# Threshold trials: fewer operations on ACT, slope and bend worked out ahead on GpSimd

## The diff under test

ACT keeps, for each trial, the Sign of the count and one operation that gives the new threshold as side x slope + ahead. GpSimd works out `slope` and `ahead` for the next trial (`foresee`), after ACT has set the threshold and while it counts; the nine bends of a tile are worked out once, in `set_range`. ACT waits for GpSimd (`foreseen`) and GpSimd for ACT (`moved`) once in each trial. The calls of `foresee` stand in GpSimd's order at the place of the count in the plan. The other hunks, left out, declare the columns and semaphores and drop one constant.

```diff
@@ -559,6 +559,8 @@
             return row[:, c[0]:c[0] + n]
 
         rank = columns(1)
+        quarters = sb("quarters", [P, TRIALS + 1], FP32)
+        bends = sb("bends", [P, TRIALS + 1], FP32)
         is_rank = sb("is_rank", [P, RANKS], FP32)
         picked = sb("picked", [P, 2, RANKS], FP32)
         last2 = columns(2)
...
@@ -569,12 +571,12 @@
         sides = columns(3)
         f = columns(2)
         exceeds = columns(2)
-        terms = columns(3)
-        curve = columns(2)
-        v = columns(1)
-        side = columns(1)
-        at = columns(1)
-        last_half = columns(1)
+        terms = columns(4)
+        scaled = columns(1)
+        side = columns(2)
+        slope = columns(1)
+        half_slope = columns(1)
+        ahead = columns(1)
         minus_t = columns(1)
         zero_bias = columns(1)
         relu = sb("relu", [P, 4, GW], FP32)
...
@@ -890,14 +892,36 @@
                 def set_range(u):
 
                     n = st.width(u)
+                    gap = (n + 1 / 3) * STEP
                     pool.wait_ge(counted, COUNTS * (nth(u) - 1) + 3)
                     link(pool.tensor_scalar(exceeds[:], sides[:, 0:2], most(n), None, ALU.is_gt))
-                    link(pool.tensor_tensor(terms[:, 0:1], exceeds[:, 0:1], exceeds[:, 1:2], ALU.subtract))
-                    link(pool.tensor_scalar(curve[:, 1:2], terms[:, 0:1], (n + 1 / 3) * STEP, None, ALU.mult))
                     link(pool.tensor_tensor(terms[:, 1:2], exceeds[:, 0:1], exceeds[:, 1:2], ALU.add))
                     link(pool.tensor_scalar(terms[:, 2:3], sides[:, 2:3], -SPREAD / min(n - P, MEAN_OF), None, ALU.mult))
-                    link(pool.tensor_scalar(curve[:, 0:1], terms[:, 1:2], -1.0, terms[:, 2:3], ALU.add, ALU.mult))
-                    pool.tensor_scalar(v[:, 0:1], exceeds[:, 0:1], 0.5, None, ALU.subtract).then_inc(ranged, 1)
+                    link(pool.tensor_scalar(terms[:, 3:4], terms[:, 1:2], -1.0, terms[:, 2:3], ALU.add, ALU.mult))
+                    link(pool.tensor_scalar(bends[:], quarters[:], terms[:, 3:4], None, ALU.mult))
+                    link(pool.tensor_tensor(terms[:, 0:1], exceeds[:, 0:1], exceeds[:, 1:2], ALU.subtract))
+                    pool.tensor_scalar(minus_t[:], terms[:, 0:1], -0.5 * gap, bends[:, 0:1], ALU.mult, ALU.add).then_inc(ranged, 1)
+                    pool.wait_ge(ranged, nth(u))
+                    link(pool.tensor_tensor(ahead[:], minus_t[:], bends[:, 1:2], ALU.add))
+                    link(pool.tensor_scalar(scaled[:], terms[:, 0:1], 0.25 * gap, None, ALU.mult))
+                    link(pool.tensor_scalar(terms[:, 1:2], terms[:, 1:2], -1.0, None, ALU.add))
+                    link(pool.tensor_scalar(slope[:], bends[:, 0:1], terms[:, 1:2], scaled[:, 0:1], ALU.mult, ALU.add))
+                    pool.tensor_scalar(half_slope[:], slope[:], 0.5, None, ALU.mult).then_inc(foreseen, 1)
+
+                def foresee(u, k):
+
+                    c = TRIALS * (nth(u) - 1) + k
+                    pool.wait_ge(moved, c)
+                    pool.wait_ge(foreseen, c)
+                    if k < TRIALS - 1:
+                        link(pool.tensor_tensor(ahead[:], minus_t[:], bends[:, k + 1:k + 2], ALU.add))
+                    link(pool.tensor_scalar(slope[:], side[:, k % 2:k % 2 + 1], bends[:, k:k + 1], half_slope[:, 0:1], ALU.mult, ALU.add))
+                    if k < TRIALS - 2:
+                        pool.tensor_scalar(half_slope[:], slope[:], 0.5, None, ALU.mult).then_inc(foreseen, 1)
+                    elif k == TRIALS - 2:
+                        pool.tensor_scalar(half_slope[:], slope[:], 0.5, bends[:, TRIALS:], ALU.mult, ALU.add).then_inc(foreseen, 1)
+                    else:
+                        pool.tensor_tensor(ahead[:], minus_t[:], slope[:], ALU.add).then_inc(foreseen, 1)
 
                 def sum_heads(u, k, hp):
...
@@ -926,6 +950,9 @@
                             pool.affine_select(out=own, in_=own, compare_op=ALU.is_ge, fill=CAUSAL,
                                                base=0, pattern=[[-1, P]], channel_multiplier=1).then_inc(causal_done, 1)
 
+                for k in range(TRIALS + 1):
+                    pool.memset(quarters[:, k:k + 1], (2 if k == TRIALS else 1) * 0.25 ** (k + 1)).then_inc(quarters_set, 1)
+                pool.wait_ge(quarters_set, TRIALS + 1)
                 for e in st.dots(0) + st.dots(1):
                     sum_heads(*e)
                 for u in range(NTB):
...
@@ -934,6 +961,8 @@
                             sum_heads(u + 2, *e[1:])
                         elif e == ("c", 2):
                             set_range(u + 1)
+                        elif e[0] == "c" and 4 <= e[1] < COUNTS - 1:
+                            foresee(u + 1, e[1] - 3)
 
             @block.scalar
             def _(act):
...
@@ -990,13 +1019,12 @@
 
                     if k == 0:
                         act.wait_ge(ranged, nth(u))
-                    else:
-                        link(act.activation(side[:], f[:, u % 2:u % 2 + 1], ACT.Sign, bias=minus_most[:, st.tile(u):st.tile(u) + 1]))
-                        link(act.activation(v[:], side[:], ACT.Identity, bias=v[:, 0:1], scale=0.5 ** (k + 1)))
-                    if k == TRIALS:
-                        link(act.activation(v[:], v[:], ACT.Identity, bias=last_half[:, 0:1]))
-                    link(act.activation(at[:], v[:], ACT.Identity, bias=curve[:, 1:2], scale=curve[:, 0:1]))
-                    link(act.activation(minus_t[:], at[:], ACT.Identity, scale=v[:, 0:1]))
+                        return
+                    c = TRIALS * (nth(u) - 1) + k
+                    link(act.activation(side[:, k % 2:k % 2 + 1], f[:, u % 2:u % 2 + 1], ACT.Sign, bias=minus_most[:, st.tile(u):st.tile(u) + 1]))
+                    act.wait_ge(foreseen, c)
+                    act.activation(minus_t[:], side[:, k % 2:k % 2 + 1], ACT.Identity, bias=ahead[:, 0:1], scale=slope[:, 0:1]).then_inc(moved, 1)
+                    act.wait_ge(moved, c)
 
                 def count(u, k):
```

More of the change, by code:

```diff
@@ L552, in attention @@
         best = sb("best", [P, 16], FP32)
-        small = iter(range(24))
-        row = sb("small", [P, 24], FP32)
+        small = iter(range(28))
+        row = sb("small", [P, 28], FP32)
         def columns(n):
@@ L610, in attention @@
         counted, ranged, pool_chain = sem("counted"), sem("ranged"), sem("pool_chain")
+        moved, foreseen, quarters_set = sem("moved"), sem("foreseen"), sem("quarters_set")
         act_chain = sem("act_chain")
@@ L845, in _ @@
                 dve.memset(zero_bias[:], ZERO).then_inc(consts_set, 1)
-                dve.memset(last_half[:], 0.5 ** (TRIALS + 1)).then_inc(consts_set, 1)
                 for e in st.dots(0) + st.dots(1):
@@ L1006, in count @@
                         act.wait_ge(causal_done, nth(u))
-                        act.wait_ge(consts_set, 3)
+                        act.wait_ge(consts_set, 2)
                     if k == COUNTS - 1 and u >= 1:
```

## The computation

```python
dots = jnp.einsum('bthd,bsd->bths', qi, ki)
idx_scores = (jax.nn.relu(dots) * wi[:, :, :, None]).sum(axis=2)
masked_scores = jnp.where(causal[None], -jnp.inf, idx_scores)
_, top_idx = jax.lax.top_k(masked_scores, K)            # K = 128
allow = jnp.zeros((b, s, s), dtype=bool).at[..., top_idx].set(True)
scores = jnp.where(allow[:, None], q_k / sqrt(DK), -jnp.inf)
out = softmax(scores) @ v                                # 16 heads
```

## Where the time went without the edit

| what | value |
|---|---|
| median of 3 runs | 2313.41 us |
| profiled execution, its own time | 2306.53 us |
| span of the profile | 2304.8 us |
| PE busy | 1842.9 us (80%) |
| ACT busy | 1543.0 us (67%) |
| DVE busy | 1393.7 us (60%) |
| POOL (GpSimd) busy | 595.8 us (26%) |
| PE / ACT / POOL busy from 300 to 400 us | 70.37 / 82.80 / 38.22 us |
| PE / ACT / POOL busy from 700 to 800 us | 85.61 / 76.23 / 38.80 us |
| ACT's exponentials (line 948) waiting for PE's scores | 352.8 us, 260 times |
| one count on ACT (line 1023), mean | 1255 ns, 240 of them and 30 of the last form |

### One profiled run, no edit

One profiled execution on the slowest core, in us unless ns is written; L12 is line 12 of the kernel. 1 busy time (PEld: TensorE's weight loads), 2 busy tenths in 40 slices (PEclk: granted clock), 3 DMA queues, 4 the chain that ended last, 5 costly groups with the idle time before them and its releaser, 6 DMA issues. The chain is left out here.

```text
span 2304.8 us, 28202 instructions
## 1 busy us (share of the span) xinstructions
PE 1842.9 (80%) x9164; PEld 695.2 (30%) x9164; DVE 1393.7 (60%) x3177; ACT 1543.0 (67%) x2880; POOL 595.8 (26%) x739
## 2 busy tenths in 40 slices
PE   7993467787878887878886777777887889967997
PEld 4661112232223222322222222222222233323333
DVE  6652677867886878512335887788787830006445
ACT  3442888877777886467885887787788546635442
POOL 5662343533343320001112533343430000000000
PEclk9996567889899999989997888998999999988998
DMA  3559420030002000332206021002000000011002
GB/s 123 164 121 157 48 43 3 4 51 3 3 8 42 1 24 1 47 40 26 32 12 112 6 28 25 3 3 28 22 1 1 1 20 1 1 41 53 0 0 73
DMA packets 79270, 78.86 MB, mean 34 GB/s; under 512 B 7905, under 2 KB 75105, under 8 KB 78993
## 3 DMA queue, kind: packets, MB, share of 16 engines
q1 hardware_dynamic: 79120, 77.04, 17.6%
HBM read 47.87 MB, written 28.57 MB: 33 GB/s over the span
## 5 line engine op out<-in xcount | busy, mean ns | idle before, releaser
L806 DVE CUSTOM_DVE_ANT_0 work<-ring,work 128x1024 bf16<-128x1024 f32 (+7 forms) x768 | 670.6, 909 | 280.3 <-PE ring L1150 273.7
L948 ACT ACTIVATE prob<-ring 128x1024 f32<-128x1024 f32 (+3 forms) x640 | 555.1, 890 | 354.0 <-PE ring L1079 352.8
L1078 PE MATMUL ring<-Q,K 99*128 99x512 bf16 (+3 forms) x1280 | 465.5, 372 | 84.8 <-ACT prob L948 42.8
L1150 PE MATMUL ring<-K,Q 96*128 96x512 bf16 (+3 forms) x1264 | 365.3, 380 | 149.6 <-DVE mx L806 45.5
L1079 PE MATMUL ring<-maskT,hide 128*128 128x512 fp8e4 (+3 forms) x1280 | 462.3, 369 | 0.0
L915 POOL TENSOR_TENSOR sc<-sc,relu 128x512 f32<-128x512 f32 (+3 forms) x234 | 262.7, 1123 | 571.2 <-DVE relu L795 345.8
L1094 PE MATMUL pO<-prob,V 128*32 128x512 f32 (+3 forms) x2560 | 317.1, 570 | 19.0 <-ACT prob L948 18.9
L1023 ACT ACTIVATE unread<-sc,small 128x256 fp8e4<-128x256 f32 (+14 forms) x240 | 301.2, 1255 | 7.8
L1150 PEld LDWEIGHTS ring<-K,Q 96*128 96x128 bf16 x1264 | 92.2, 100 | 487.7 <-DVE mx L806 183.9
L1078 PEld LDWEIGHTS ring<-Q,K 99*128 99x128 bf16 x1280 | 130.4, 102 | 351.4 <-ACT prob L948 139.6
L1068 PE MATMUL ring<-kiT,qi_t 64*128 64x512 f32 (+3 forms) x624 | 174.9, 641 | 50.0 <-DMA qi_t<-qi_scratch 26.2
(11 more groups left out here) (159 smaller groups left out, 2169.8 us busy)
## 6 DMA issues: line engine op xcount, KB each, us to landing
qk_parts<-stage SPq DMA_DIRECT2D x16, 768.0 KB, 7.4
K<-qk_parts SPq DMA_DIRECT2D x48, 256.0 KB, 10.8
Q<-qk_parts SPq DMA_DIRECT2D x48, 256.0 KB, 10.7
xn<-x_dram SPq DMA_DIRECT2D x8, 512.0 KB, 7.0
qi_scratch<-qi SPq DMA_DIRECT2D x8, 512.0 KB, 3.1
xg<-x_dram SPq DMA_DIRECT2D x8, 512.0 KB, 4.1
x_scratch<-xg SPq DMA_DIRECT2D x8, 512.0 KB, 2.9
x<-x_scratch SPq DMA_DIRECT2D x8, 512.0 KB, 5.9
```

What stands on the lines that cost most here:

```text
L806: dve.tensor_tensor_reduce(out=junk[:, c % 2, 0:w], in0=view(key, w), in1=bias[:, k * PW:k * PW + w], scale=1.0, scalar=-3.0e38, op0=ALU.a ...
L948: act.activation(prob[:, (2 * n + p) % 4, :, c0:GW], ring[slot][:, :, c0:GW], ACT.Exp, scale=float(DK) ** -0.5).then_inc(taken["exp"], 1)
L1078: pe.matmul(r[:, a, c0:GW], keys(g, h, j * P, P), Q99[g % 2][:, h, c0:GW], start=True, stop=False)
L1150: mm = pe.matmul(r[:, c // 512, 0:cw], Q99[g % 2][0:KR, h, t * P:(t + 1) * P], (first_keys[:, h, :] if u == NT else keys(g, h, k * PW + c, ...
```

## A guess before measuring

TensorE, ACT and VectorE were taken to run in lock step over three PSUM slots, so of at most 180 us saved on ACT 75 us counted: 2313 - 75 = 2238 us, between 2190 and 2290.

## Timing with the edit

Slower: a run takes 0.58% more time than it did.

The changed kernel takes 2330.33 us (median of 6 runs, 2326.08 to 2335.3), the kernel before 2317.57 us (6 runs, the three of the table of before among them). The ratio is 1.0058, with a 95% interval of 1.0031 to 1.0085: about half a per cent slower.

What follows compares the result with a forecast made beforehand.

Steps and rivals of the forecast that it cites:

- ACT loses 170 us of work: ACT's threshold operations: 263.2 us of four lines removed, 92.6 us for 240 new operations added, net 170 us.
- That is worth about 75 us: Whole kernel: of at most 180 us that ACT saves, a bit under half, 75 us, was taken as time gained.
- the ring: Three PSUM slots over which TensorE, ACT and VectorE run in lock step; PE fills its slots and stops during a count.
- some 100 us of PE's waits for ACT's exponentials: Mixed stretch: PE waits 42.8 + 39.1 us in the two largest groups, some 20 us in smaller ones.
- a bound: At most 180 us saved if ACT alone set the pace: net 170 us of work and about 10 us of gaps.
- The terms take about 1 us and are mostly hidden behind the count: GpSimd's three linked operations per trial, about 1 us, mostly hidden behind a 1.25 us count, the next Sign and exponentials.
- the 0.27 us taken for one "with a gap": Each of GpSimd's three linked operations for a trial was put near 0.27 us, gap included.
- some tenths of a microsecond: Narrow tiles: the part of GpSimd's three operations per trial that was expected to show as time.
- The way to the other side: GpSimd's in-order head sums delay ACT some 2 us in half of 240 trials: 240 us, near 2370 us; slower, chance 0.08.

## Afterwards

### Why the prediction was wrong

The main cause, shown by experiment: ACT waits for GpSimd's terms (slope and bend of the next threshold), and those terms stand in GpSimd's order behind head sums and table additions. The forecast was 2238 us, between 2190 and 2290; the kernel took 2330.33 us, against 2317.57 before. ACT's idle time ahead of its new operation is 167.1 us in the changed kernel. With the same instructions, only the terms put ahead of up to two of the plan's head-sum steps, it fell to 87.9 us and the time to 2280.26 us. With ACT's wait taken away altogether (constant operands, so that the search no longer finds the threshold, but GpSimd does all the same operations) it fell to 8.0 us and the time to 2233.76 us. Each step gives back about 0.6 us of time for each us of waiting: 50.1 for 79.2, then 46.5 for 79.9.

Point by point:

- *ACT loses 170 us of work.* Right: its busy time fell by 168.7 us.
- *That is worth about 75 us, since PE and ACT pace each other over the ring.* Right in size, for the part that it spoke of: with ACT's wait gone the kernel was 85.6 us faster than the kernel before, and most of the rest showed up as 83.8 us more waiting of the exponentials for PE. The prediction had read some 100 us of PE's waits for ACT's exponentials out of the trace; all of them together were 108.3 us before and 41.5 with ACT's wait gone, 66.8 less. That 75 comes so near is in part luck: it was a choice below a bound and no sum.
- *The terms take about 1 us and are mostly hidden behind the count.* This is the step that failed. The operations do take about 0.9 us (the 0.27 us taken for one "with a gap" is the row's 272 ns without one, which cost the sum nothing), and where no head sum or table addition runs when ACT asks, they are hidden: 2.8 us of waits in 66 trials. But the sum counted operations and not the queue that they stand in, and so put at next to nothing a wait that came to 167.1 us. In the trial whose timeline was read, a block of two head sums and two table additions kept GpSimd 4.9 us (2.63 + 1.27 + 1.04). Against that stand a count of 1.25 us in the mean, a Sign and perhaps one exponential, some 2 to 3 us. In the two narrowest searched tiles of the first batch, too, where some tenths of a microsecond were to show, ACT waited 9.5 and 6.6 us in 8 trials each.
- *The way to the other side: sums ahead of the terms cost 2 us in half of the 240 trials, 240 us, 2370 us in all, at a chance of 0.08.* The mechanism was named rightly and taken for unlikely. Measured: 63 waits with sums in the way, 2.5 us each in the mean, 158.0 us of waiting. It need not reach 240 us to turn the sign: at 0.6 us of time for each us of wait the wait cost 96.6 us (2330.33 less 2233.76), against a gain of 85.6 without it.

The trace of before held the number that was missing. The fixed plan puts several head sums between the counts of nearly every tile. Head sums and table additions kept GpSimd busy 422.5 us (262.7 + 87.6 + 72.2), and of the head sums' 571.2 us of idle time 561.5 were waits for VectorE. The table additions, columns as in rows 1:

```profile
L921 POOL TENSOR_TENSOR sc<-sc,tables 128x512 f32<-128x512 f32 (+3 forms) x78 | 87.6, 1123 | 6.1
L922 POOL TENSOR_TENSOR sc<-sc,tables 128x512 f32<-128x512 f32 (+3 forms) x78 | 72.2, 926 | 6.1
```

A queue that was a quarter busy in the mean (26%) can be fully busy for 5 us at a time, just when ACT asks.

Few long waits also ate up an evenly spread saving. PE's waits for ACT's exponentials were 108.3 us before and 111.2 in the changed kernel, though ACT had 168.7 us less to do. The group ahead of the scores' products fell from 42.8 to 26.5 us; the one ahead of the maxima's products rose from 39.1 to 60.8, and its longest wait from 2.4 to 5.9 us. Before, none of these waits was longer than 2.5 us; in the changed kernel nine were, 40.0 us together, and during eight of the nine ACT stood waiting for the terms for a part of the time. So three slots of PSUM carried PE over the short stops of ACT and not over these.

Two other explanations are ruled out by numbers. That GpSimd now waits for ACT, and sums come late, costs nothing measurable: with neither engine waiting for the other between counts the time was 0.9637 of the time before, against 0.9628 with only ACT free. And GpSimd's 759 further instructions don't explain the loss: with ACT not waiting, GpSimd ran just as many and the kernel was faster than before. Nor do they slow VectorE: its maxima take 910 ns against 909, its products with the head weights 673 against 672, and GpSimd's own head sums 1123 ns in both. The Trainium skill, in "SBUF — State Buffer", section "SBUF: two separate sides", has the ports that GpSimd shares with VectorE as an exclusive lock, taken against VectorE operations of some kinds. The durations in this trace show no such loss.

What stays open is how much of the 87.9 us that remain with the terms put first could be had by a finer order, and why some tiles of middle width gain nothing even with no wait of ACT left; neither was tried. Open, too, is how much of the 85.6 us could be kept with thresholds that are right: the kernel without the wait does not find them.

### What to carry to other kernels

When a step moves to another engine's queue, its price for the one who waits can be as much as its own duration plus the longest block that may stand ahead of it in that queue (here 0.9 and 4.9 us); compare that with the time between the request and the need (here some 2 to 3 us). A low busy share of the receiving engine (here 26%) says nothing of this: look at the timeline around the request, and put the short operations that another engine waits for ahead of the long ones that nobody needs yet. Evenly spread savings that are real can be lost to fewer, longer stops, as they were here behind a ring of three slots.

### What the runs showed of the hardware

- The exchange itself is cheap: in the trial whose timeline was read the terms end at 581.89 us and ACT's operation starts at 581.98 us.
- On GpSimd an operation on 128x1 with two arithmetic steps, each with a column as its operand, takes 344 ns (line 918); one with a single step and an immediate number takes 209 ns (line 920).
- From 300 to 400 us TensorE's granted clock was lower where the engine stood idle more (stretch, us, then busy us with counts of PE, PEld, DVE, ACT, POOL, then granted clock, DMA share, GB/s; first before, then changed, then with ACT not waiting):

```profile
300.00:400.00 100.00, 70.37 (x317) 24.05 (x318) 73.20 (x188) 82.80 (x198) 38.22 (x54) 0.74 0.18 26
```

```profile
300.00:400.00 100.00, 64.81 (x267) 20.54 (x266) 68.92 (x174) 57.88 (x130) 55.33 (x123) 0.69 0.19 26
```

```profile
300.00:400.00 100.00, 77.66 (x382) 26.18 (x382) 80.63 (x188) 74.21 (x154) 64.36 (x136) 0.80 0.19 28
```

The column behind POOL's is 0.74 before, 0.69 in the changed kernel and 0.80 where ACT doesn't wait: a mixture of the two levels, 1.2 and 2.4 GHz, with more of the lower one where PE stood idle more (64.81 us busy against 77.66). The stretches hold somewhat different tiles. Over the whole span the mean granted clock was 0.886 to 0.891 in the changed kernel's runs and 0.908 to 0.912 with ACT not waiting, and PE's busy time for the same 9164 products 1848.8 and 1822.3 us: the clock carries a part of the gain. For the loss that isn't shown, as seven runs of the kernel before had 0.888 to 0.891, like the changed kernel; its profiled execution (0.897, PE busy 1842.9 us) was a quick one.
